# Layer norms of the whole batch: the exponential of a chunk placed directly behind that chunk's logarithm on ScalarE

**Profile.** One profiled execution on the slowest core, in us unless ns is written; L12 is line 12 of the kernel. 1 busy time (PEld: TensorE's weight loads), 2 busy tenths in 40 slices (PEclk: granted clock), 3 DMA queues, 4 the chain that ended last, 5 costly groups with the idle time before them and its releaser, 6 DMA issues.

```text
span 860.4 us, 13383 instructions; the slowest of 8 cores (854.9 to 860.4 us)
## 1 busy us (share of the span) xinstructions
PE 636.0 (74%) x4846; PEld 393.9 (46%) x4846; DVE 600.2 (70%) x1268; ACT 479.5 (56%) x829; POOL 279.7 (33%) x243
## 2 busy tenths in 40 slices
PE   5698898959950026416889753579999999999995
PEld 2455343434320023116355321257777777777774
DVE  2786464964258886987457459378888888888883
ACT  3377646601360015653679355147777787777774
POOL 0465000571220000000556113155555554555550
PEclk9799999979985559555879877599999999999997
DMA  7296000000100000000000120121321404141010
GB/s 197 90 275 194 1 0 1 0 0 1 49 14 27 16 3 1 0 0 1 1 1 2 37 87 0 45 98 35 106 88 45 145 21 161 32 162 32 21 34 22
DMA packets 13280, 43.99 MB, mean 51 GB/s; under 512 B 3888, under 2 KB 5280, under 8 KB 10912
## 3 DMA queue, kind: packets, MB, share of 16 engines
q1 hardware_dynamic: 11088, 31.63, 12.2%
q10 hardware_dynamic: 2128, 11.52, 3.9%
HBM read 33.12 MB, written 0.13 MB: 39 GB/s over the span
## 4 chain that ended last, share of the span: by engine, by line
PE 56%; DVE 23%; ACT 12%; issue 5%; DMA 2%; POOL 1%; ACTq 0%; DVEq 0%; SPq 0%
PE ps L1712 5%; PE ps L248 4%; PE ps L357 3%; PE ps L1776 3%; PE ps L1811 3%; PE ps L1748 3%; PE ps L364 3%; PE ps L1836 2%; PE ps L251 2%; PE ps L1859 2%; PE ps L1816 2%; PE ps L1756 2%; PE ps L1804 2%; DVE big L1043 2%; PE ps L680 2%
## 5 line engine op out<-in xcount | busy, mean ns | idle before, releaser
L469 POOL TENSOR_TENSOR scratch<-scratch,small 128x1024 f32<-128x1024 f32 x32 | 60.8, 1902 | 45.7 <-DVE small L524 45.7
L2138 POOL TENSOR_TENSOR scratch<-big 128x512 f32<-128x512 f32 x24 | 35.9, 1498 | 102.0 <-issue 92.7
L2490 POOL TENSOR_SCALAR x<-x,small 128x512 f32<-128x512 f32 x4 | 6.2, 1563 | 169.0 <-PE ps L248 169.0
L269 DVE TENSOR_TENSOR xn<-ps,scratch 128x512 f32<-128x512 f32 (+1 forms) x33 | 22.1, 681 | 53.0 <-ACT scratch L264 52.9
L258 ACT ACTIVATE scratch<-ps 128x512 f32<-128x512 f32 (+1 forms) x34 | 19.8, 582 | 66.7 <-PE ps L248 66.7
L1712 PE MATMUL ps<-big 128*128 128x128 f32 x384 | 51.3, 284 | 2.3 <-ACT big L1954 2.2
L1712 PEld LDWEIGHTS ps<-big 128*128 128x128 f32 x384 | 47.9, 197 | 10.3 <-issue 9.0
L524 DVE TENSOR_REDUCE small<-scratch 128x16 f32<-128x1024 f32 x32 | 39.0, 1219 | 15.9 <-ACT scratch L447 15.2
L357 PE MATMUL ps<-constants,scratch 128*128 128x128 f32 x256 | 39.3, 302 | 11.9 <-ACT scratch L418 10.2
L248 PE MATMUL ps<-x,constants 128*128 128x512 f32 (+1 forms) x52 | 33.0, 738 | 16.6 <-DMA constants<-constants_d 10.5
L2158 POOL TENSOR_TENSOR big<-scratch 128x512 f32<-128x512 f32 x24 | 37.0, 1542 | 24.7 <-DVE scratch L2242 24.7
(11 more groups left out here) (385 smaller groups left out, 1909.2 us busy)
## 6 DMA issues: line engine op xcount, KB each, us to landing
big<-local_attn ACTq DMA_DIRECT2D x4, 2050.0 KB, 7.8
big<-fside SPq DMA_DIRECT2D x8, 1024.0 KB, 8.1
xn<-y SPq DMA_DIRECT2D x24, 192.0 KB, 2.6
big<-local_attn SPq DMA_DIRECT2D x2, 2050.0 KB, 8.3
big<-y SPq DMA_DIRECT2D x24, 128.0 KB, 2.5
weights<-weights_d SPq DMA_DIRECT2D x1, 2164.0 KB, 14.4
big<-local_ffn ACTq DMA_DIRECT2D x4, 537.5 KB, 4.4
constants<-constants_d SPq DMA_DIRECT2D x1, 1356.5 KB, 13.7
```

Of the source, the lines that this page charges most:

```text
L469: nc.gpsimd.tensor_tensor(by_head(prob[j % 3]), by_head(prob[j % 3]), per_head(mx[j % 2]), ALU.subtract)\
L2138: nc.gpsimd.tensor_tensor(by_pair(uq), by_pair(q_sw), shared_table(1, blk), ALU.mult).then_inc(sem("lo_uq"), 1)
```

**Timings so far.**

| what | value |
|---|---|
| time, median of 3 runs | 863.86 us (863.36 to 898.42) |
| time of the profiled execution | 862.16 us |
| its span on the slowest core | 860.4 us (cores: 854.9 to 860.4) |
| busy, share of the span: PE / DVE / ACT / POOL | 74% / 70% / 56% / 33% |
| chain that ended last: PE / DVE / ACT / issue | 56% / 23% / 12% / 5% |
| L258 square, ACT, x34 | 19.8 us busy, 582 ns each; 66.7 us of idle time before them, ended by PE L248 |
| L269 product, DVE, x33 | 22.1 us busy, 681 ns each; 53.0 us of idle time before them, 52.9 ended by ACT L264 |

**Task.**

```python
def _layernorm(x, axis=-1, eps=1e-05):
    m = jnp.mean(x, axis=axis, keepdims=True)
    v = jnp.var(x, axis=axis, keepdims=True)
    return (x - m) / jnp.sqrt(v + eps)

# first attention block, with two further norms inside
x = x_q + o @ Wo.T
h = gelu(layer_norm(x, g1, be1) @ W1.T + b1)
x = x + h @ W2.T + b2
return layer_norm(x, g2, be2)

# every block of the outer function:
# x = x + jnp.tanh(gate) * block(_layernorm(x), ...)
```

**Modification.** In ScalarE's list the exponential of a chunk now follows the logarithm of the same chunk, instead of coming one round later behind the logarithm of the next chunk. The wait on the logarithm's semaphore goes with it, so it is now a wait on the instruction just ahead. The same instructions run, in the same number; a call over one chunk keeps its order.

```diff
         def ln_act(act, base, n=NC, w=CH):
-            for c in range(n + 2):
+            for c in range(n + 1):
                 if c < n:
                     act.wait_ge(sem("ln_centred"), base + c + 1)
                     nc.scalar.activation(part(sc2, c, w), bank(c)[:, 0:w], ACT.Square).then_inc(sem("ln_square"), 1)
-                if 0 < c <= n:
+                if c > 0:
                     act.wait_ge(sem("ln_var"), base + c)
                     nc.scalar.activation(part(sc2, c - 1, w), bank(n + c - 1)[:, 0:w], ACT.Ln, bias=C("eps")).then_inc(sem("ln_log"), 1)
-                if c > 1:
-                    act.wait_ge(sem("ln_log"), base + c - 1)
-                    nc.scalar.activation(part(sc2, c - 2, w), part(sc2, c - 2, w), ACT.Exp, scale=-0.5).then_inc(sem("ln_rstd"), 1)
+                    act.wait_ge(sem("ln_log"), base + c)
+                    nc.scalar.activation(part(sc2, c - 1, w), part(sc2, c - 1, w), ACT.Exp, scale=-0.5).then_inc(sem("ln_rstd"), 1)
```

**Effect.** Faster: a run takes 0.94% less time than it did.

| what | before | after |
|---|---|---|
| time, median of 5 runs | 863.86 us | 856.92 us (854.24 to 897.8) |
| ratio | | 0.9906, 95% interval 0.9884 to 0.9927 |
| profiled execution, its span | 862.16, 860.4 us | 854.24, 852.4 us |
| spans of the eight cores | 854.9 to 860.4 us | 850.1 to 852.4 us |

The ratio is worth 8.1 us of 863.86 us (6.3 to 10.0 us). The slowest core fell by 8.0 us and the fastest by 4.8 us: the eight cores, which run the same instructions, moved closer together. The profiled execution of after is the fastest of its five.

The account below looks back on a forecast made before the run. The prediction took ScalarE's order to lie on the path in the four-chunk norms. Gains of 2.0 us (eight norms), 1.2 us (chunk-by-chunk feeding) and 1.2 us (two further places) made 4.4 us: 859.5 us, range 855.5 to 864.

Parts of the forecast that it names:

- chunk 0 ready 1.6 us earlier: In each four-chunk norm, chunk 0 would be ready about 1.6 us earlier, and the chunks between by less.
- a gap of 0.04 us between a logarithm and its own exponential: Where an exponential follows its own logarithm, it was taken to start 0.04 us after that logarithm.
- ScalarE's end 0.25 us earlier: At each four-chunk norm's end: 0.52 us less behind the last logarithm, less two deductions, leaves some 0.25 us.
- 0.15 us for the pushed squares: Deduction at each norm's end: 0.15 us for a later last square and mean, as exponentials push the squares.
- overlap: Deduction at each norm's end: about 0.1 us for overlap lost between ScalarE's instructions.
- 0.25 + 1.2 = 1.45 us: Where one norm feeds the next chunk by chunk: 0.25 us from ScalarE's earlier end, 1.2 us more from early chunks.
- eight equal terms: All eight four-chunk norms were each to gain 0.25 us from ScalarE's earlier end, 2.0 us together.
- 1.2 us for early chunks behind two more: Attention projections and the global maximum behind the eighth norm: about 0.6 us more each, two of three places counted.
- The strongest way to the other side: In each of eight norms, the exponential's wait and pushed squares delaying TensorE's means lose 0.5 us, giving 868 us.

**Why the prediction was right in direction and range, and half the size.**

The prediction said 859.5 us, a gain of 4.4 us, within 855.5 to 864 us. The ratio of 0.9906 is 855.7 us, a gain of 8.1 us, just inside the range; the median was 856.92 us.

**The main cause.** The changed order delivers each chunk earlier. On one of the fastest cores of each profile, which had nearly the same half TensorE clock (1.2 GHz; 209.9 us before, 212.7 us after), that is worth 4 us (763.7 to 759.7 us from the second norm on); 2.5 us of it lie where the third norm, inside the first attention block, feeds the fourth. The slowest core, which sets the time, gained 7.2 us over the same stretch (769.1 to 761.9 us), about 3 us more. Its half clock did not fall in sum (228.6 and 229.6 us), but in the three intervals from the sixth norm to the norm over one chunk it fell from 110.8 to 104.4 us, and these took 5.2 us less, against 1.6 us on the fast core. The rest of the slowest core's 8.0 us is its earlier arrival at the second norm, which varies by some 2 us between the cores of one profile anyway.

**Right: the mechanism within a norm.** The prediction had chunk 0 ready 1.6 us earlier; VectorE's first product ended 1.58 us earlier (5.54 to 3.96 us after the first square). It had a gap of 0.04 us between a logarithm and its own exponential, taken from the norm over one chunk; it is 0.03 us at 512 columns. It had ScalarE's end 0.25 us earlier; the last exponential ends 0.22 us earlier (8.16 to 7.94 us) and the last product 0.30 us. It took off 0.15 us for the pushed squares; the last logarithm starts 0.15 us later. On overlap, the Trainium skill, "ScalarE: Activation LUTs", section "What ACT_TABLE_LOAD costs", says that ScalarE instructions back to back overlap by about 93 ns; the trace agrees, with 0.10 us where the next one does not need the result.

**Mis-sized: where one norm feeds the next.** The prediction gave this 0.25 + 1.2 = 1.45 us. With the new order in the third norm alone, the interval from its first square to that of the next fell from 10.3 to 10.6 us to 8.1 us on every core, by 2.3 to 2.5 us. Of this 1.57 us is the earlier delivery that was counted. The other 0.7 to 0.95 us comes with TensorE's clock: before, TensorE waited 2.07 us for VectorE, its clock fell to 1.2 GHz within 0.3 us of the start of the centring product behind that wait and rose again only within the next norm; now it waits 0.35 us and runs on at 2.4 GHz, with a granted clock of 1.00 over the stretch instead of 0.92 on the slowest core. The half clock stood there on all 16 profiled cores with the old order in the third norm, and on none of 40 with the new one. The Trainium skill, "TensorE: Matmul & The Clock Gate", section "What's actually happening", puts it as "the default state is throttled, and activity releases the throttle"; the trace agrees, with 0.92 and 1.00. The later stages gain too: in the stage behind, 13 of 16 cores needed 89.7 us or more where the third norm had the old order, and 3 of 40 needed over 89 us where it had the new one; how that comes about was not shown. So the third norm alone measured 4.5 us (0.9948, interval 0.9928 to 0.9968).

**Missed: the clock of the slowest core behind the sixth norm.** The prediction added delays on one path and took the clock as given. But eight cores run this program, the slowest counts, and the half-clock time between the sixth and seventh norm is 51.2 us on some cores and 64.9 us on others. In the kernel before, a core with 64.9 us needed 80.7 + 82.6 + 48.5 = 211.8 us for three intervals, where one with 51.2 us needed 207.5 us, with the same instructions. With the old order in the sixth norm 12 of 32 profiled cores had 64.9 us; with the new order none of 24. It goes with the order of that norm alone, in one profiled execution each: with the third norm changed alone there were five such cores of eight; with the third and sixth changed, none; with the third, seventh and eighth changed, three. The times of those runs are too close to show it.

The clock records in the traces settle more. The instant at which TensorE's clock first falls behind the sixth norm's first square differs between cores, and the half clock up to the seventh norm follows it in steps (all 56 cores counted above):

| clock falls behind the square | old order | new order |
|---|---|---|
| 12.24 to 12.34 us | 64.9 us (4 cores) | no core |
| 12.35 to 12.50 us | 64.9 us (8 cores) | 61.4 us (4 cores) |
| 12.57 to 12.70 us | 61.4 us (4 cores) | 51.2 us (7 cores) |
| 12.78 to 13.12 us | 51.2 us (12 cores) | 51.2 us (11 cores) |
| 13.14 to 13.82 us | 51.2 us (1 core), 61.4 us (3 cores) | 54.6 us (1 core), 61.4 us (1 core) |

Up to 12.70 us the new order has the shorter half clock at the same instant, as if the steps had moved by something like the 0.3 us by which the norm delivers earlier. Where only the exponentials of chunks 0 and 1 came earlier and the norm ended 0.15 us later, five cores whose clock fell at 12.36 to 12.48 us had 64.9 us, as with the old order. So an earlier first chunk alone does not do it. Luck has a part in it: no core with the new order had its fall ahead of 12.35 us, so it is not shown that 64.9 us cannot occur there. What makes the clock take these steps stays open.

**Wrong: eight equal terms.** The 2.0 us for eight norms at 0.25 us, and the 1.2 us for early chunks behind two more, were spread in the wrong places. The first norm gave nothing that can be told from a spread of over 1 us between cores: 9.94 us from its first square to its last product before and 9.93 us after. The fourth shows 9.69 and 9.67 us, but its chunks come in otherwise since the third was changed: with the third changed alone it needed 9.98 us, so its own order gives 0.3 us. On the fast core of each profile the intervals behind the sixth and seventh gained only 0.2 and 0.3 us, the one behind the fifth 0.6 us, and the one behind the eighth, where VectorE reduces each chunk for a global maximum, 1.2 us. The last stage, from the norm over one chunk to the end, took 0.6 to 0.9 us back, together with some 4 us more of half clock; that is seen wherever the eighth norm had the new order. So it is luck in part that the 4.4 us of the sum lie near the 4 us of the fast core.

**Where early alone is not enough.** With the exponentials of chunks 0 and 1 moved forward and those of chunks 2 and 3 left behind the last logarithm, the kernel took 863.62 us, ratio 0.9982 (0.9957 to 1.0007). ScalarE then stood idle 0.64 us for the last mean and ended the norm 0.15 us later than before. The next norm began as early as with the full change, and then waited 1.79 us instead of 0.71 us for its second chunk, which VectorE finishes only behind its product for the third. So the gain needs the third exponential in front of the last logarithm, where it fills ScalarE's wait for TensorE.

**The strongest way to the other side**, 0.5 us lost in each norm to the wait on the instruction just ahead, did not come: that wait costs about 0.13 us, and the logarithm behind TensorE's last mean starts 0.15 us later.

**What to carry to other kernels.**

Before an in-order list is staggered to hide a dependence, read from the trace what the dependence costs (here 0.13 us) and what the stagger delays (here 1.6 us for the first chunk); a step that was held back is best put where its engine waits for another one. A time on eight cores is that of the slowest core, so compare cores of one profile stage by stage: where identical instructions differ by 4 us, a small shift can win or lose as much as all that it moves on the path. And a chunk that is ready early is worth nothing if the chain then waits for a later one.

**What the runs showed of the hardware that was not expected.**

The cores of one execution lose time to TensorE's clock in a few distinct patterns. Behind the sixth norm the 32 profiled cores with the old order there had 51.2, 61.4 or 64.9 us of half clock, and the interval to the seventh norm was 78.5 to 78.7, 79.4 to 79.5 or 80.7 to 80.8 us with them. Which of them a core had went with the instant at which its clock first fell there: 64.9 us where that was 12.24 to 12.50 us behind the norm's first square, 61.4 us at 12.60 to 12.70 us, 51.2 us at 12.85 to 13.31 us, and 61.4 us again at 13.8 us.

A wait ahead of one product can cost more than its length: where TensorE waited 2.07 us instead of 0.35 us, its clock fell to 1.2 GHz on all 16 cores, and the first result behind the wait came a further 0.55 to 0.95 us later. Behind the wait of 1.79 us, which the kernel with chunks 0 and 1 alone moved forward has at a like place, the clock fell on one core of eight.

On one of the chips cores 0 to 3 had a granted clock of 0.81 for 15.1 us between the second and the third norm, in both profiles taken there, and needed 42.3 us where cores 4 to 7 needed 40.2 us.
